# One of 48 gathered tiles by SyncE, and three loads moved to ScalarE's queue, in a graph layer

## The edit

SyncE takes one tile of 48 instead of one of 72, in two halves of 64 rows, with up to 32 registers loaded at a time, in periods 5 to 33; at a period's first group its program has the row fetches and nothing else. The loads of block rows, norms and first sums are issued by ScalarE.

```diff
-HAND_REGS = 16
+HAND_REGS = 32
 HAND_FIRST = 5
-HAND_EVERY = 3
-ADD_CYCLES = 3
-HAND_PARTS = (0, 43, 86, P)
+HAND_EVERY = 2
+ADD_CYCLES = 5
+HAND_PARTS = (0, 64, P)
...
-        cycles = (periods - HAND_FIRST) // CYCLE
+        cycles = (periods - HAND_FIRST) // CYCLE - 1
-        hand_end = HAND_FIRST + cycles * CYCLE + HAND_EVERY + 1
+        hand_end = periods
...
 # SyncE
             def group(k, b, q, i, r, adds_residual):
-                if q == 2:
-                    load_rows(k, b)
-                    if known(k, 0):
-                        sp.wait_ge(passed, RING + GROUPS)
-                        load_acc(2, 1, AHEAD)
-                    elif not known(k, periods):
-                        sp.wait_ge(acc_shifted, k)
-                        carry_waits(sp)
-                        load_acc(k + 2, 1 - b, AHEAD)
+                if q == 0:
                     hand_part(k, i, r)
...
 # ScalarE, group: after the copy of a group's sum
+                if q == 2:
+                    load_sn(k, b)
+                    if not known(k, 0, periods):
+                        act.wait_ge(acc_shifted, k)
+                        carry_waits(act)
+                        load_acc(k + 2, 1 - b, AHEAD)
+                if known(k, 0) and q == RING:
+                    act.wait_ge(h_stored, 16 * (supers + 1))
+                    act.wait_ge(tables_set, 1)
+                    load_rows(0)
+                if known(k, 0) and q == GROUPS - 1:
+                    load_acc(2, 1, AHEAD)
...
 # ScalarE, part 0: after the copy of h_blk
+                    if not known(j, periods):
+                        load_rows(j + 1)
```

More of the change, by code:

```diff
@@ L484, in hand_part @@
                     hand_rows(buf, part)
-                if part == HAND_EVERY - 1 and not (isinstance(k, int) and k + HAND_EVERY + 1 >= hand_end):
+                if part == HAND_EVERY - 1 and not (isinstance(k, int) and not HAND_FIRST <= k + HAND_EVERY + 1 < hand_end):
                     hand_load_idx(k + HAND_EVERY + 1, 1 - buf)
@@ L859, in _, with load_acc, load_rows, load_sn @@
             act.wait_ge(small_loaded, 64)
+            def load_acc(m, b, to):
+                at = act.value_load(seg_at[0:1, m:m + 1] if isinstance(m, int) else seg_at[0:1, bass.ds(m, 1)],
+                                   min_val=0, max_val=segs)
+                act.dma_start(acc[:, b, :, to:to + NB],
+                             init_dram[bass.ds(at, 1), :, :, :].rearrange("a p s n -> p (a s) n")).then_inc(acc_loaded[b], 16)
+            def load_rows(j):
+                start, _, w = block_of(j)
+                if not known(j, 0):
+                    act.wait_ge(h_turned, j)
+                    carry_waits(act)
+                if w == NB:
+                    act.dma_start(h_rows[0:margin, :, :], h_dram[bass.ds(start, NB), :].rearrange("(c p) n -> p c n", c=2)
+                                 ).then_inc(rows_loaded, 16)
+                else:
+                    for c in range(-(-w // margin)):
+                        n = min(margin, w - c * margin)
+                        act.dma_start(h_rows[0:n, c, :], h_dram[start + c * margin:start + c * margin + n, :]
+                                     ).then_inc(rows_loaded, 16)
+            def load_sn(j, b):
+                start, _, w = block_of(j)
+                if not known(j, 0, 1):
+                    act.wait_ge(blk_done, j - 1)
+                    carry_waits(act)
+                act.dma_start(sn[:, b, 0:w], snorm[bass.ds(start, w), :].rearrange("n k -> k n").to_broadcast([P, w])
+                             ).then_inc(sn_loaded[b], 16)
             def group(k, b, q, i, r, adds_residual):
```

## What the kernel has to compute

```python
h = jnp.maximum(_layernorm(x), 0.0)
e = concat([h[src], h[dst]], axis=1) @ W1 + b1
deg = seg(ones)                              # segment sums over dst
mean_agg = seg(e) / jnp.maximum(deg, 1.0)[:, None]
w = eig[:, 0]
wn = w / (seg(jnp.abs(w)) + 1e-8)[dst]
dir_av = seg(e * jnp.abs(wn)[:, None])
dir_dx = jnp.abs(seg(e * wn[:, None]) - h)
out = concat([h, mean_agg, dir_av, dir_dx], axis=1) @ W2 + b2
out = relu(batchnorm(out * snorm_n) * gamma + beta)
return x + (h + out)
```

## Baseline

| | |
|---|---|
| median of 3 runs | 1117.65 us (1111.24 to 1118.46) |
| profiled execution | 1112.57 us |
| its span | 1110.6 us |
| granted TensorE clock, mean | 0.929 |
| PE busy | 791.9 us, 71% |
| DVE busy | 653.1 us, 59% |
| ACT busy | 264.1 us, 24% |
| POOL busy | 797.6 us, 72% |
| DMA queue q0 (POOL's gathers) | 107.66 MB, 33.4% of 16 engines |
| DMA queue q1 | 62.76 MB, 18.2% of 16 engines |

### Its profile

The page is one execution under the profiler, slowest core; times in us unless marked ns, Lnnn a source line. Parts: engine busy times, 40 slices in busy tenths (PEclk is TensorE's granted clock), DMA queues, the critical chain, the costliest instruction groups (busy, mean ns, idle before and its releaser), DMA issues.

```text
span 1110.6 us, 21032 instructions
## 1 busy us (share of the span) xinstructions
PE 791.9 (71%) x4997; PEld 618.5 (56%) x4997; DVE 653.1 (59%) x1786; ACT 264.1 (24%) x534; POOL 797.6 (72%) x844
## 2 busy tenths in 40 slices
PE   2058867777867777777777777676877767777776
PEld 1036656555655555665555556555656655656665
DVE  6967755556555565655565665555555456555575
ACT  5863212111111111111111111111111111211116
POOL 6767777777777777777777777777777777777710
PEclk9989999889899998988899998999899899988998
DMA  9966454544545554555554454445454554445405
GB/s 319 342 208 204 143 148 124 165 123 136 153 135 150 148 149 144 147 146 147 135 161 135 127 149 137 143 146 147 142 148 146 147 147 142 120 138 151 143 25 231
DMA packets 106644, 171.88 MB, mean 155 GB/s; under 512 B 17925, under 2 KB 76017, under 8 KB 106513
## 3 DMA queue, kind: packets, MB, share of 16 engines
q0 software_dynamic: 39408, 107.66, 33.4%
q1 hardware_dynamic: 66017, 62.76, 18.2%
q10 hardware_dynamic: 1088, 0.00, 0.1%
HBM read 156.72 MB, written 13.64 MB: 153 GB/s over the span
## 4 chain that ended last, share of the span: by engine, by line
POOL 41%; issue 26%; DMA 12%; PE 10%; DVE 4%; ACT 4%; SPq 1%; DVEq 0%; POOLq 0%; ACTq 0%
POOL ring L599 40%; DMA ring<-h_rows,idx 12%; PE bank L691 5%; PE bank L708 2%; PE bank L715 2%; ACT y_t L903 2%; POOL raw L599 1%; DMA xh<-in_x 1%; PE bank L701 1%; ACT y_t L817 1%; DVE early_stats L959 1%; PE bank L702 1%; ACT ring L838 1%; ACT acc L838 0%; DVE acc L1100 0%
## 5 line engine op out<-in xcount | busy, mean ns | idle before, releaser
L599 POOL DMA_INDIRECT ring<-h_rows,idx x765 | 738.1, 965 | 236.7 <-issue 227.5
L691 PE MATMUL bank<-ring,sel 128*64 128x257 f32 x1556 | 229.5, 413 | 261.9 <-DMA ring<-h_rows,idx 231.4
L1100 DVE TENSOR_TENSOR acc<-acc,bank 128x189 f32 x416 | 146.1, 351 | 305.7 <-PE bank L702 168.9
L691 PEld LDWEIGHTS bank<-ring,sel 128*64 128x64 f32 x1556 | 107.2, 142 | 333.8 <-issue 191.1
L866 ACT ACTIVATE grp<-bank 128x257 f32<-128x257 f32 x208 | 80.5, 387 | 761.8 <-PE bank L702 753.2
L708 PE MATMUL bank<-acc,w 128*128 128x182 f32 (+2 forms) x840 | 159.2, 346 | 0.0
L715 PE MATMUL bank<-acc,w 128*128 128x182 f32 (+2 forms) x840 | 152.4, 327 | 0.2 <-ACT acc L893 0.2
L708 PEld LDWEIGHTS bank<-acc,w 128*128 128x128 f32 x840 | 149.2, 216 | 0.0
L715 PEld LDWEIGHTS bank<-acc,w 128*128 128x128 f32 x840 | 134.6, 199 | 0.5 <-ACT acc L893 0.4
L701 PE MATMUL bank<-ident,grp 128*128 128x128 f32 x416 | 98.3, 321 | 11.6 <-DVE acc L1100 11.2
L1115 DVE TENSOR_TENSOR spread_b<-spread_b,bank 128x364 f32<-128x364 f32 (+2 forms) x105 | 55.2, 526 | 85.2 <-PE bank L708 79.7
(11 more groups left out here) (103 smaller groups left out, 579.4 us busy)
## 6 DMA issues: line engine op xcount, KB each, us to landing
acc<-first_sums SPq DMA_DIRECT2D x34, 819.0 KB
ring<-h_rows,idx POOLq DMA_INDIRECT x765
raw<-h_rows SPq DMA_DIRECT2D x640, 1.0 KB
thr<-h_rows SPq DMA_DIRECT2D x640, 1.0 KB
xh<-in_x SPq DMA_DIRECT2D x12, 512.0 KB, 10.7
h_rows<-y_t SPq DMA_DIRECT2D x12, 512.0 KB
h_rows_sb<-h_rows SPq DMA_DIRECT2D x33, 182.0 KB
out<-xh SPq DMA_DIRECT2D x11, 512.0 KB
```

The costliest lines, as they stand in the source:

```text
L599: pool.indirect_dma_start(out=to[:, 0:D], out_offset=None, in_=h_dram, in_offset=bass.IndirectOffsetOnAxis(ap=idx[:, b, q * TILES + t:q * ...
L691: last = pe.matmul(group_ps[q % 2][u * COLS:(u + 1) * COLS, :], sel[:, q % 2, t, :], rows, start=(v == 0), stop=(v == RUN_TILES - 1), tile ...
L1100: dve.tensor_tensor(to, to, turned[:, :, u, 0:SEL].rearrange("p h (v n) -> p v h n", v=SUMS), ALU.add).then_inc(added, 1)
```

## Expected

The prediction took GpSimd's row gathers to bound the loop: five fewer at 1.26 us save 6.3 us, SyncE just about keeps up, ScalarE's added issues cost nothing. Likeliest 1,113 us, range 1,104 to 1,136.

## On the chip

New time over old: 1.0209, so slower.

The changed kernel takes 1137.76 us (median of 4 runs, 1137.09 to 1138.17) against 1115.88 us before (4 runs on the same chip): a ratio of 1.0209, 95% interval 1.0185 to 1.0233 (the quotient of the two medians alone is 1.0196). It is slower by about 22 us, and 1.8 us above the forecast range of 1,104 to 1,136 us.

A forecast was written before the change was run, and what follows sets the result against it.

The forecast's parts named there:

- Five gathers fewer are worth 6.3 us, and that lies on the path: GpSimd's row gathers: 15 tiles fetched by SyncE instead of 10 save five gathers of 1.26 us each on the path.
- A row costs about 0.425 us, 128 rows 54 us: SyncE's row fetches: pace taken from 43 rows in 20.91 us with two register loads of 1.24 and 1.42 us inside.
- A 32-register load takes 1.3 to 2.5 us: SyncE's register loads: all four of a tile of the cheap kind, 1.3 to 2.5 us each, an estimate.
- 61 to 66 us a tile ... at 64 us it is a few microseconds late at the very end: SyncE's tile fetch: rows, four register loads and 2 us list wait; fifteenth tile lands between about 990 and 1065 us.
- the likeliest case: Whole kernel: SyncE just about keeps up, 1,113 us; a time within 1% of before was given 0.70.
- is wanted near 1028 us: SyncE's fifteenth tile: needed 23 gathers before the last one of the kernel before, and five saved.
- Can begin at 71 us: SyncE's first tile: can begin soon after the weights are issued at 67.3 us, say at 71.
- ScalarE takes three issues a period, which I count as nothing: ScalarE, busy 24% of the span: three moved load issues of 0.3 to 0.6 us a period cost nothing.
- The slower case that was written down: SyncE: a 32-register load costs 3.5 us, a tile 70 us, the last lands 95 us late; about 1,200 us.

## Afterwards

### Why the prediction was wrong

The forecast was 1,113 us, no change within 1%: five gathers saved on GpSimd, and SyncE just able to keep up with one tile in 48. It was slower by 2.1%, because SyncE did not keep up.

The main cause: SyncE's fetch of a tile costs 65.85 us in the changed kernel, and two periods, which were all it had, last about 59.2 us (47 gathers of about 1.26 us). The first tile's rows were issued by 138.4 us and used at 191.9 us, a lead of 53.5 us; it shrinks by some 6.6 us a tile, so it lasts for the first eight or nine. TensorE's first wait for such a tile, the tenth, ended at 736.8 us, and GpSimd's gathers stopped behind TensorE. The last row was issued at 1060 us where it was wanted near 1028, and the rest of the program still had to run after it. Four traces, of the changed kernel and of variants in which only SyncE's own program differs (fewer registers a load; the next index list fetched during the tile before; that and its loop unrolled), tie the end of the span to that row:

| kernel | tile every | last row issued | end of span | between |
|---|---|---|---|---|
| changed, 16 registers at a time | 67.32 us | 1081.8 us | 1157.2 us | 75.5 us |
| changed | 65.85 us | 1060.0 us | 1136.3 us | 76.3 us |
| changed, list fetched ahead | 64.82 us | 1047.6 us | 1125.1 us | 77.5 us |
| changed, list ahead and loop unrolled | 63.50 us | 1029.7 us | 1107.2 us | 77.5 us |

Each row is one traced execution.

Point by point:

- "Five gathers fewer are worth 6.3 us, and that lies on the path." The size was right, the condition not met. Once SyncE came all but in time, with each list fetched during the tile before it and SyncE's loop unrolled, the kernel took 1109.76 against 1115.19 us before, 5.4 us less; GpSimd's last gather there began at 1054.35 us, in the kernel before at 1058.56.
- "A row costs about 0.425 us, 128 rows 54 us." Right: a tile's 128 rows span 60.8 us, and less the three register loads of 2.12 us inside that leaves 54.4 us.
- "A 32-register load takes 1.3 to 2.5 us." Right: 2.03 to 2.16 us, all four of a tile cheap. Together they take 8.5 us, 0.9 more than the middle of that range gives.
- "61 to 66 us a tile ... at 64 us it is a few microseconds late at the very end." This is the step that failed. The tile took 65.85 us, the top of that range, and the likeliest case was reckoned with 64 (54.4 for the rows, 7.6 for the loads, 2 for the list). The missing 1.85 us count fifteen times, 28 us. The loads are 0.9 us of it. The rest lies between two tiles, where 2.95 us passed instead of 2: waits for the later lists came to 14.7 us, about 1.05 us a tile; the jumps back of SyncE's loop, a term that the sum left out, were followed by 2.58 to 4.94 us four times, 13.5 us in all or 0.97 us a tile; the remaining 0.9 us, by difference, are the small instructions around them. The list lands while SyncE stands at a jump, so the jumps' net price is smaller: from one tile's start to the next it was 67.2 us on average where SyncE jumped (four times) and 65.3 us where it did not (ten times).
- The last tile "is wanted near 1028 us", which is 23 gathers before GpSimd's last one of before, and five saved. The sum does not come out: 28 gathers of 1.26 us before 1058.56 us give 1023 us. The figure was near by luck: with the lists ahead and the loop unrolled, TensorE began to wait for that tile at 1029.0 us.
- The range of 1,104 to 1,136 us was narrower than its own terms. At 66 us a tile the last tile was to land at 1065 us, 37 us late; on top of about 1,111 us for a SyncE in time (1117.65 us less 6.3) that is 1,148 us.
- "Can begin at 71 us." SyncE asked for its first index list at 68.57 us, and the first register load began at 75.0, so 4 us more. Together 71 + 15 x 64 = 1031 us became 75 + 15 x 65.85 = 1063 us, within 3 us of the last row, issued at 1060.0 us.
- "ScalarE takes three issues a period, which I count as nothing." Right: with the loads on ScalarE and the old rate of one tile in 72 the ratio to the kernel before was 0.9998 (0.9980 to 1.0016).
- The slower case that was written down, register loads of 3.5 us and 1,200 us, named the right engine but the wrong term.

The jump is of a kind that the Trainium skill describes (Runtime: NRT & Kernel Launch, "Instruction fetch mechanics"): a taken branch whose target lies outside the pages held must fetch them before the engine goes on. The trace agrees as far as it goes: each jump of SyncE's loop, whose body fetches two tiles of 128 rows, was followed by 2.5 to 4.9 us of nothing, and the unrolled program did without them. In each of these eight stalls, four in the changed kernel and four with the list fetched ahead, the trace has one to three packets on a queue marked as instruction (q14), which has 108 packets in the changed kernel's whole profile, some one in 10 us. Whose instructions they are the trace does not tell, and that fetching them is what fills the stalls was not tried by itself.

### What to carry to other kernels

When work goes from a saturated engine to a helper, reckon the helper's whole serial cycle, with waits for its own small loads and jumps of its loop, against the time between two deliveries, here 65.85 us against about 59. What a cycle is too long by adds up over all deliveries, while double buffers and a lead at the start hide only the first ones, here nine of fifteen. Where the margin is smaller than the spread of one estimated term, "just in time" is not the likeliest case: multiply the spread by the number of deliveries first. Here 5 us of spread in a tile's cost were 75 us at the fifteenth tile. Removing the list waits and the jumps turned a loss of 2.1% into a gain of 0.5%, at the same rate of one tile in 48.

### What the runs showed of the hardware

- The jump back of SyncE's loop cost 2.5 to 4.9 us with nothing to wait for, in the changed kernel and in the one with each list fetched ahead. Where the loop ended and SyncE went on without jumping (seen in the latter, at 793.8 us), no gap was longer than 0.1 us.
- A register load's time went with where in the list it began, for the lists in SBUF used here. Sixteen values from entry 0 or 16 took 0.99 and 1.24 us (62 and 77 ns each), thirty-two from entries 0, 32, 64 and 96 took 2.03 to 2.16 us (about 66 ns each), sixteen from entry 59 took 3.66 us (229 ns each); eleven from entry 32 lay between, 1.42 us (129 ns each). The Trainium skill (Runtime: NRT & Kernel Launch, "Instruction fetch mechanics") gives about 200 ns a register even in bulk, for loads that it describes as coming from HBM. Here, from SBUF, the load from entry 59 is near that, the loads of 62 to 77 ns are about a third of it, and for these lists the measurement decides. That the starting entry alone makes the difference was not isolated.
- In the changed kernel SyncE's first list, 512 bytes issued right behind 1.5 MB of weights, let it go on 6.4 us after its issue; ten later lists held it for 14.7 us together.
